# Vision tower: last normalisation scaled one turn later, soft attention's output by tile parity, its first projections inside the last expert chunk

## The chip, the cores and the metric

The kernel runs on one core of one Trainium2 chip. The metric is the device time of one execution in microseconds (us), lower is better; the time of a kernel is the median of its runs.

## The reference, cut to what matters

128 images of 96 x 96 become 128 x 64 tokens of width 64, which pass through four residual blocks. What is computed, in short:

```python
h = tokens(x) @ W + b                                   # wavelet maps, resized
h = h + relu(sigmoid_attention(layernorm(h)) @ Wo)      # 8 heads
h = h + top2_of_8_experts(layernorm(h))                 # gelu, "ffn" of level 0
# "soft" block (level 1 attention)
xn = layernorm(h)
q, k, v = xn @ Wq + bq, xn @ Wk + bk, xn @ Wv + bv
a = softmax(q @ k.T / 64) @ v
y = relu(batchnorm(a @ Wl + bl))                        # mean, variance over all tokens
h = h + (y + xn)
# dense experts of level 1
xn = layernorm(h)
w = softmax(mean_over_images(xn) @ Wr + br)
h = h + weighted_sum_of_8_experts(xn, w)                # each: relu, relu, linear
```

## The kernel before, in words

The tokens lie in `h` as 64 tiles of 128 rows (two images of 64 tokens) by 64 columns. A chunk is 4 tiles, so every stage loops over 16 chunks. The five engines have each their own program, written out chunk by chunk, and meet in semaphores. Nothing plans the order at run time: it is the order of the calls in each engine's program. A ring of six PSUM banks (`BankRing`, filled in by `plan_ring`) fixes which bank each product uses; a product may start when the engine that empties the bank has emptied its use six places before. Bank 6 takes the transposed activations and bank 7 the sums.

Every chunk of every block needs a layer normalisation, numbered n = 0 to 63 (16 for each of four blocks). One normalisation is: statistics on VectorE (DVE), an inverse root on GpSimd (POOL), the scaling, a half-precision high part on ScalarE (ACT, `high_part`), its low part on POOL (`low_part`), the transposition of both on TensorE (PE, `turn16`) and the copy out of PSUM on ACT (`x16_out`). `norms_at(t)` gives the norms whose statistics are taken in turn t; `scales_at` and `turns_at` are the same list one and two turns later. Turns 16 to 31 are the chunks of the expert stage, turns from 32 on are turns of the soft stage.

**Expert stage** (`moe_body`, chunk c): PE makes the first products of chunk c+1 (`moe_up`), folds the sum of chunk c-1 (`moe_fold`) and makes the second products of chunk c (`moe_down`, four, in two halves). DVE weighs each (`weigh`), POOL sums the four (`expert_sum`) and DVE adds the folded sum to `h` (`add_experts`); only then can the next block's statistics of that chunk be taken.

**Soft stage**: in turn i PE turns norm 32+i if one is due, makes the scores of chunk i+1 (`soft_scores`), the projections of chunk i+2 (`soft_proj`), the output of chunk i-1 (`soft_out`) and the transposition of the probabilities of chunk i (`soft_turn_p`). The loop starts at i = -2. `soft_out` makes eight 64 x 64 products, first the four of the even tiles, then, behind a wait of PE on its own semaphore `out_even`, the four of the odd ones.

**Dense normalisation** (norms 48 to 63), a loop over i. Turn i on DVE is `scale_dense(i-2)` (L1472), `centre(i)` (L1450 adds the attention to `h`, L1453 sums it, L1458 subtracts the mean into `xn`) and `variance(i-1)` (L1465). ACT makes `apply_bn(i+1)` (L989), `x16_out(i-3)` (L793), `high_part(i-2)` (L793 into `xcat`) and `square(i)` (L998). POOL makes `low_part(i-2)` (L688) and `root_dense(i-1)` (L770, then the power L642). PE makes `bn_back(i+1)` (eight 64 x 64 products with the identity, L1549) and `dense_turn(i-2)`: `turn16` (L1656) and four products that sum the features (L1972) into bank 7. `xn` and `xcat` have four buffers: `centre(c)` waits for `feat_done`, the feature sum of chunk c-4:

```python
if c >= 4:
    dve.wait_ge(n_split, n - 3)
    dve.wait_ge(feat_done, c - 3)
```

After this loop the gate is computed and the dense experts run over the 16 chunks.

## Time and profile before

| what | value |
|---|---|
| median of 3 runs | 678.37 us (677.95 to 684.18) |
| profiled execution | 678.05 us |
| its span | 676.3 us |
| busy: PE, DVE, ACT, POOL | 550.6, 391.4, 398.5, 289.3 us |
| TensorE's mean granted clock | 0.854 of full speed |

The span goes from the first to the last recorded instruction; 1.75 us of the execution lie around it. The stages in the span, by eye from the timeline: tokens to about 120, sigmoid attention to 285, expert stage to 442, soft stage to 497, batch norm to 500, dense normalisation to 565, gate and dense experts to the end. A busy share says how much of the time an engine works, not what it waits for; for that the timeline and the waits are read.

### The profile page before, as it was taken

The page shows a single profiled execution, that of the slowest core. Times are in us where ns is not written, and L with a number is a line of the kernel's source. Part 1 is how long each engine was busy: PE and PEld are TensorE (multiplying, and loading weights), DVE is VectorE, ACT ScalarE, POOL GpSimd, SP SyncE. Part 2 cuts the span into 40 slices and gives each one's busy share as a digit, 9 for nine tenths or more (in the row PEclk, how much of TensorE's full clock was granted, in tenths as well). Part 3 has the DMA queues.
Part 4 walks back from the last instruction along what each step waited for, and adds up shares of the span by engine and source line. Part 5 has one row for each costly group of instructions (what it writes and reads, how often), then busy time and mean ns, then how long its engine had stood idle before and what let it go on. Part 6 is the DMA issues. An engine that isn't in the chain of part 4 may idle for free.

```text
span 676.3 us, 14647 instructions
## 1 busy us (share of the span) xinstructions
PE 550.6 (81%) x5451; PEld 308.7 (46%) x5451; DVE 391.4 (58%) x1094; ACT 398.5 (59%) x730; POOL 289.3 (43%) x502
## 2 busy tenths in 40 slices
PE   4573357876899999869999999769957767999996
PEld 1141126453577777323333334458735653433332
DVE  1342654466555767229788777656745562565555
ACT  2134675795688878956767777347724544355541
POOL 9304333215466655366666677642215542600000
PEclk9866755898999999979999999769955556799999
DMA  9561111000000003032243433000000000010011
GB/s 212 127 155 31 32 44 47 20 1 2 1 3 3 2 17 117 1 99 92 68 157 94 145 119 116 0 2 2 4 1 1 1 2 1 8 24 19 21 25 32
DMA packets 45718, 31.30 MB, mean 46 GB/s; under 512 B 34160, under 2 KB 35920, under 8 KB 45648
## 3 DMA queue, kind: packets, MB, share of 16 engines
q1 hardware_dynamic: 44592, 29.68, 16.2%
q0 software_dynamic: 1056, 0.68, 0.6%
q8 instruction: 44, 0.72, 0.5%
q14 instruction: 26, 0.21, 0.1%
HBM read 25.90 MB, written 4.46 MB: 45 GB/s over the span
## 4 chain that ended last, share of the span: by engine, by line
PE 57%; DVE 14%; ACT 10%; POOL 8%; issue 7%; SPq 3%; DMA 1%; DVEq 0%; POOLq 0%; ACTq 0%
PE bank L1549 51%; POOL rstd L642 4%; ACT x16all L793 3%; ACT arena L909 2%; PE bank L1656 2%; SPq L577 2%; ACT xn L829 1%; DVE xn L1458 1%; POOL late L725 1%; PE bank L1663 1%; PE bank L2036 1%; DVE x32all L1218 1%; POOL xcat L688 1%; DVE xn L1472 1%; DVE xn L1211 1%
## 5 line engine op out<-in xcount | busy, mean ns | idle before, releaser
L1549 PE MATMUL bank<-x16all,whi 128*128 128x512 f16 (+1 forms) x320 | 112.4, 385 | 5.5 <-ACT arena L909 2.5
L1549 PE MATMUL bank<-x16all,wlo 128*128 128x512 f16 (+1 forms) x320 | 111.1, 380 | 0.0
L793 ACT ACTIVATE x16all<-bank 128x512 f16<-128x512 f16 x64 | 68.0, 1062 | 71.9 <-PE bank L1656 71.5
L909 ACT ACTIVATE arena<-bank,b1c,wscale 128x512 f32<-128x512 f32 x128 | 90.7, 783 | 10.2 <-PE bank L1549 10.2
L725 POOL TENSOR_TENSOR late<-late 128x512 f32<-128x512 f32 x48 | 60.9, 1270 | 53.5 <-DVE late L1347 53.5
L1656 PE MATMUL bank<-ident,xcat 128*128 128x128 f16 x256 | 31.0, 258 | 52.8 <-POOL xcat L688 49.3
L1549 PE MATMUL bank<-arena,w 128*64 128x512 f32 x256 | 64.8, 621 | 4.5 <-DVE late L1347 4.3
L642 POOL TENSOR_TENSOR rstd<-rstd,minus_half 128x4 f32<-128x4 f32 x64 | 65.2, 1019 | 5.0
L1235 DVE COPY arena<-bank 128x512 f32<-128x512 f32 x80 | 52.5, 686 | 25.6 <-PE bank L1549 25.5
L688 POOL TENSOR_TENSOR xcat<-xn,xcat 128x256 f16<-128x256 f32 x64 | 43.2, 681 | 49.0 <-ACT xcat L793 49.0
L1549 PEld LDWEIGHTS bank<-x16all,whi 128*128 128x128 f16 (+1 forms) x320 | 29.7, 105 | 70.5 <-ACT arena L909 24.2
L1347 DVE SCALAR_TENSOR_TENSOR late<-bank,cols,stage 128x512 f32<-128x512 f32 x64 | 46.2, 738 | 25.7 <-issue 14.0
L1656 PEld LDWEIGHTS bank<-ident,xcat 128*128 128x128 f16 x256 | 19.2, 113 | 79.3 <-POOL xcat L688 55.9
L1549 PE MATMUL bank<-arena 128*64 128x64 f32 (+2 forms) x1056 | 51.5, 237 | 0.1
L868 ACT ACTIVATE arena<-bank,sig_scale 128x512 f32<-128x512 f32 x64 | 39.3, 691 | 19.4 <-PE bank L1549 19.4
L793 ACT ACTIVATE arena<-bank 128x512 f32<-128x512 f32 (+1 forms) x56 | 31.9, 591 | 28.1 <-PE bank L1549 27.9
L1523 DVE SCALAR_TENSOR_TENSOR stage<-bank,neg_t,x32all 128x512 f32<-128x512 f32 x64 | 43.6, 745 | 4.0 <-PE bank L1549 2.0
L1014 ACT ACTIVATE arena<-bank,t 128x512 f32<-128x512 f32 x64 | 39.3, 687 | 8.3 <-PE bank L1549 8.2
L665 POOL TENSOR_TENSOR rstd<-mv,ln_eps 128x4 f32<-128x4 f32 x48 | 9.9, 206 | 79.6 <-DVE mv L1199 65.8
L1549 PE MATMUL bank<-whi,x16all 128*64 128x256 f16 (+2 forms) x448 | 41.0, 240 | 0.0
L1549 PEld LDWEIGHTS bank<-arena 128*64 128x64 f32 (+2 forms) x1056 | 37.9, 141 | 6.8 <-issue 2.5
L1549 PE MATMUL bank<-arena,x32all 64*64 64x256 f32 x512 | 34.5, 400 | 7.8 <-DVE arena L1235 7.8
(225 smaller groups left out, 1043.7 us busy)
## 6 DMA issues: line engine op xcount, KB each, us to landing
stage<-expert_weights SPq DMA_DIRECT2D x128, 128.0 KB, 2.9
stage<-in_x_dram SPq DMA_DIRECT2D x8, 576.0 KB, 5.4
tokens<-late SPq DMA_DIRECT2D x8, 256.0 KB, 2.3
h<-tokens SPq DMA_DIRECT2D x8, 256.0 KB, 3.1
out_dram<-h SPq DMA_DIRECT2D x16, 128.0 KB, 2.0
arena<-in_L_ffn_W_dram SPq DMA_DIRECT2D x2, 256.0 KB
x32all<-in_L_attn_Wo_dram SPq DMA_DIRECT2D x2, 128.0 KB, 5.1
w<-in_L_ffn_W_dram POOLq DMA_DIRECT2D x1, 256.0 KB, 7.3
```

What stands on the lines that cost most here:

```text
L642: return nc.gpsimd.tensor_tensor(dst, src, minus_half_like(src), ALU.pow)
L688: nc.gpsimd.tensor_tensor(xcat[:, n % 4, :, D:2 * D], xn[:, :, n % 4, 0, :], xcat[:, n % 4, :, 0:D], ALU.subtract).then_inc(n_split, 1)
L725: nc.gpsimd.tensor_tensor(y[:, 0, :], y[:, 0, :], y[:, k, :], ALU.add).then_inc(tree_step, 1)
L793: return nc.scalar.activation(dst, src, ACT.Copy)
L868: nc.scalar.activation(dst, bank_of(ck, "att", name)[:, :], func, scale=sig_scale[:, 0:1]).then_inc(act_emptied, 1)
L909: nc.scalar.activation(gbuf[:, ck.u, e, :], bank_of(ck, "up", f"e{e}")[:, :], ACT.Gelu, bias=b1c[:, e:e + 1], scale=scale_of(wscale, "W1") ...
L1014: nc.scalar.activation(dst, bank_of(ck, stage, f"p{k}")[:, :], ACT.Relu, bias=bias).then_inc(act_emptied, 1)
L1235: v.tensor_copy(dst, bank_of(ck, "att", name)[:, :]).then_inc(dve_emptied, 1)
L1347: v.scalar_tensor_tensor(out=prod[:, ck.u, k, :], in0=bank_of(ck, "down", f"k{k}")[:, :], scalar=cols[:, 48 + k:49 + k], in1=bw[:, ck.u, k ...
L1523: v.scalar_tensor_tensor(out=h2w[:, ck.u, k, :].rearrange("p (b f) -> p b f", f=S), in0=bank_of(ck, "two", f"p{k}")[:, :].rearrange("p (b ...
L1549: return mm(out, lhsT, rhs, start=start, stop=stop)
L1656: last = nc.tensor.transpose(d[:, P * t:P * t + P], xcat[:, n % 4, t, :], ident16[:, :])
```

## The change

Four things are changed.

1. **Dense normalisation.** `scale_dense`, `low_part`, `high_part` and `dense_turn` of a chunk come at turn i-3 where they came at i-2, and `x16_out` at i-4 where it came at i-3; the loop has one more turn. The root of a chunk still comes at i-1.
2. **`bn_back`** makes two 128 x 128 transpositions in place of eight products with the identity. The clearing of bank 7 (`clear_bank7`) is gone; the first feature product starts the sum instead.
3. **`soft_out`** takes even and odd tiles in turn, each with its own half of the rows and of the output's partitions, with no wait in between.
4. **The entry to the soft stage.** The projections of soft chunks 0 and 1 and the scores of chunk 0 move into the two halves of the last expert chunk, before its second products; DVE's `soft_v` and `soft_shift` for them move there as well, and the loop starts at i = 0. `add_experts` and `moe_fold` of the last chunk come at i = 0, and norm 47 has its statistics in turn 33 where it had them in turn 32, so its transposition comes at i = 3.

```diff
@@ def norms_at(t):
-    return [CHUNKS - 1 + t] if t <= 2 * CHUNKS else []
+    if t >= 2 * CHUNKS:
+        return [3 * CHUNKS - 1] if t == 2 * CHUNKS + 1 else []
+    return [CHUNKS - 1 + t]
@@ POOL, dense normalisation
-            for i in range(CHUNKS + 2):
-                if i >= 2:
-                    low_part(i - 2 + 3 * CHUNKS)
+            for i in range(CHUNKS + 3):
+                if i >= 3:
+                    low_part(i - 3 + 3 * CHUNKS)
                 if 1 <= i <= CHUNKS:
                     root_dense(Chunk(i - 1, 0, i - 1, False))
@@ ACT, soft stage
-            for i in range(-2, CHUNKS + 1):
-                if 0 <= i < CHUNKS:
+            soft_qk(Chunk(0, 0, 0, False))
+            soft_qk(Chunk(1, 1, 1, False))
+            soft_exp(Chunk(0, 0, 0, False))
+            for i in range(CHUNKS + 1):
+                if i < CHUNKS:
@@ ACT, dense normalisation
-                if i >= 3:
-                    x16_out(i - 3 + 3 * CHUNKS, bank[6])
-                if 2 <= i < CHUNKS + 2:
-                    high_part(i - 2 + 3 * CHUNKS)
+                if i >= 4:
+                    x16_out(i - 4 + 3 * CHUNKS, bank[6])
+                if 3 <= i < CHUNKS + 3:
+                    high_part(i - 3 + 3 * CHUNKS)
@@ DVE, moe_body
+                if not has(ck, 1):
+                    soft_v(Chunk(0, 0, 0, False))
                 weigh(ck, 0)
...
                 for n in norms_at(t):
                     statistics(n)
+                if not has(ck, 1):
+                    soft_shift(Chunk(0, 0, 0, False))
+                    soft_v(Chunk(1, 1, 1, False))
                 weigh(ck, 2)
@@ DVE, dense normalisation
-            for i in range(CHUNKS + 2):
-                if i >= 2:
-                    scale_dense(i - 2)
+            for i in range(CHUNKS + 3):
+                if i >= 3:
+                    scale_dense(i - 3)
@@ PE, moe_body
                     if more:
                         for e in range(4):
                             moe_up(nx, 4 * half + e)
+                    else:
+                        if half:
+                            soft_scores(c0)
+                        soft_proj((c0, c1)[half])
@@ PE, soft_out
-                for t2 in (0, 1):
-                    if t2 == 1:
-                        wait_apart(pe, out_even, ck.c + 1)
...
+                for at in range(0, 256, 64):
+                    for t2 in (0, 1):
+                        half = slice(64 * t2, 64 * t2 + 64)
+                        last = fmm(bk[half, at:at + 64], vv[half, ck.c % 3, at:at + 64], pT[half, at:at + 64])
+                last.then_inc(ring_full, 1)
@@ PE, bn_back
-                for t in range(CT):
-                    for e2 in (0, 1):
...
+                for th in (0, 1):
+                    last = nc.tensor.transpose(bank_of(ck, "back", "y")[:, P * th:P * th + P], yT[:, c % 2, P * th:P * th + P],
+                                               ident)
@@ PE, dense normalisation
             bn_back(0)
-            clear_bank7()
-            for i in range(CHUNKS + 2):
+            for i in range(CHUNKS + 3):
                 if i + 1 < CHUNKS:
                     bn_back(i + 1)
-                if i >= 2:
-                    dense_turn(i - 2)
+                if i >= 3:
+                    dense_turn(i - 3)
```

`plan_ring` follows the new order of the products.

DVE at the entry of the dense normalisation, before:

```order
L1450 TENSOR_TENSOR h<-h,bank0 128x256
L1453 TENSOR_REDUCE rsum<-h 128x4
L1458 SCALAR_TENSOR_TENSOR xn<-rsum,h 128x4x64
L1450 TENSOR_TENSOR h<-h,bank1 128x256
L1453 TENSOR_REDUCE rsum<-h 128x4
L1458 SCALAR_TENSOR_TENSOR xn<-rsum,h 128x4x64
L1465 TENSOR_REDUCE rsum<-x32all 128x4
L1472 TENSOR_TENSOR xn<-xn,rstd 128x4x64
L1450 TENSOR_TENSOR h<-h,bank2 128x256
L1453 TENSOR_REDUCE rsum<-h 128x4
L1458 SCALAR_TENSOR_TENSOR xn<-rsum,h 128x4x64
```

and with the change (lines 13 further down: L1463, L1466, L1471 are `centre`, L1478 is `variance`, L1485 is `scale_dense`):

```order
L1463 TENSOR_TENSOR h<-h,bank0 128x256
L1466 TENSOR_REDUCE rsum<-h 128x4
L1471 SCALAR_TENSOR_TENSOR xn<-rsum,h 128x4x64
L1463 TENSOR_TENSOR h<-h,bank1 128x256
L1466 TENSOR_REDUCE rsum<-h 128x4
L1471 SCALAR_TENSOR_TENSOR xn<-rsum,h 128x4x64
L1478 TENSOR_REDUCE rsum<-x32all 128x4
L1463 TENSOR_TENSOR h<-h,bank2 128x256
L1466 TENSOR_REDUCE rsum<-h 128x4
L1471 SCALAR_TENSOR_TENSOR xn<-rsum,h 128x4x64
L1478 TENSOR_REDUCE rsum<-x32all 128x4
L1485 TENSOR_TENSOR xn<-xn,rstd 128x4x64
```

The scaling of chunk 0 stands behind the centring of chunk 2 and the variance of chunk 1, where it stood ahead of them; from there on each scaling has one more chunk's root ahead of it.

PE in the last expert chunk, before; `arena,w2` are the second products, `ident16,xcat` is `turn16` of norm 44, `consts,late` the fold of chunk 14, and the last row is the start of soft chunk 0's projections:

```order
L1549 MATMUL bank1<-arena,w2 64x512 x2
L1549 MATMUL bank2<-arena,w2 64x512 x2
L1549 MATMUL bank3<-arena,w2 64x512 x2
L1656 MATMUL bank6<-ident16,xcat 128x128 x4
L1549 MATMUL bank7<-consts,late 128x64 x4
L1549 MATMUL bank4<-arena,w2 64x512 x2
L1549 MATMUL bank5<-arena,w2 64x512 x2
L1549 MATMUL bank0<-x16all,whi 64x256 x2
```

and with the change; `wlo,x16all 64x64` is the end of soft chunk 0's projections, `x32all` its scores, and the rows behind them are chunk 1's projections, with the fold of chunk 14 and the last two second products behind those:

```order
L1562 MATMUL bank4<-wlo,x16all 64x64 x2
L1562 MATMUL bank5<-arena,w2 64x512 x2
L1562 MATMUL bank0<-arena,w2 64x512 x2
L1669 MATMUL bank6<-ident16,xcat 128x128 x4
L1562 MATMUL bank1<-x32all 64x64 x8
L1562 MATMUL bank2<-x16all,whi 64x256 x2
L1562 MATMUL bank2<-x16all,wlo 64x256 x2
L1562 MATMUL bank3<-x16all,whi 64x256 x2
```

The first two second products stand behind the projections of soft chunk 0, and the fold and the last two behind its scores and chunk 1's projections.

## Rows read from the trace of the kernel before

**Rows 1.** Windows (busy us, PEclk) of two stretches: soft and dense normalisation.

```profile
460.00:487.00 27.00, 26.32 (x584) 21.40 (x584) 20.67 (x61) 20.04 (x52) 6.13 (x10) 1.00 0.02 4
504.00:531.00 27.00, 19.27 (x217) 15.90 (x216) 15.48 (x37) 12.58 (x28) 12.44 (x20) 0.50 0.01 2
```

**Rows 2.** Waits, 508.2 to 555.4 us: total, times, longest.

```profile
DVE xn L1472 <- POOL rstd L642: 18.3, 13, 1.4
```

**Rows 3.** Timeline of one dense-normalisation turn: start, us, engine, line, operation [idle before].

```profile
522.78 0.43 DVE L1472 TENSOR_TENSOR xn<-xn,rstd 128x256 f32<-128x256 f32 x1 [1.41 <-POOL rstd L642]
...
523.24 0.42 ACT L793 ACTIVATE xcat<-xn 128x256 f16<-128x256 f32 x1 [0.77 <-DVE xn L1472]
...
523.73 0.67 POOL L688 TENSOR_TENSOR xcat<-xn,xcat 128x256 f16<-128x256 f32 x1 [0.99 <-ACT xcat L793]
524.03 0.65 DVE L1458 SCALAR_TENSOR_TENSOR xn<-rsum,h 128x256 f32<-128x256 f32 x1
...
524.46 0.61 PE L1656 MATMUL bank<-ident,xcat 128*128 128x128 f16 x4 [0.93 <-POOL xcat L688]
524.61 0.41 DVE L1465 TENSOR_REDUCE rsum<-x32all 128x4 f32<-128x256 f32 x1
524.71 0.42 ACT L998 ACTIVATE x32all<-xn 128x256 f32<-128x256 f32 x1 [1.06 <-DVE xn L1458]
...
524.99 1.12 PE L1972 MATMUL bank<-consts,xn 128*64 128x64 f32 x8
...
525.10 0.20 POOL L770 TENSOR_SCALAR rsum<-rsum 128x4 f32<-128x4 f32 x1 [0.70 <-DVE rsum L1465]
525.38 1.01 POOL L642 TENSOR_TENSOR rstd<-rsum,minus_half 128x4 f32<-128x4 f32 x1
525.53 0.57 ACT L793 ACTIVATE x16all<-bank 128x512 f16<-128x512 f16 x1
...
526.42 0.43 DVE L1472 TENSOR_TENSOR xn<-xn,rstd 128x256 f32<-128x256 f32 x1 [1.41 <-POOL rstd L642]
```

**Rows 4.** Timeline at both ends of the same loop.

```profile
501.96 2.07 PE L1923 MATMUL bank<-zero,ones 1*128 1x512 f32 x2
502.15 0.42 DVE L1450 TENSOR_TENSOR h<-h,bank 128x256 f32<-128x256 f32 x1 [1.92 <-PE bank L1549]
...
559.50 0.41 DVE L1465 TENSOR_REDUCE rsum<-x32all 128x4 f32<-128x256 f32 x1
```

**Rows 5.** Timeline of two pairs of a DVE operation with two SBUF inputs beside POOL.

```profile
226.97 0.67 POOL L688 TENSOR_TENSOR xcat<-xn,xcat 128x256 f16<-128x256 f32 x1 [0.90 <-ACT xcat L793]
227.01 0.77 DVE L1281 SCALAR_TENSOR_TENSOR lg<-lg,logits 128x128 f32<-128x128 f32 x1
...
306.78 1.06 POOL L642 TENSOR_TENSOR rstd<-rstd,minus_half 128x4 f32<-128x4 f32 x1
307.64 0.29 DVE L1281 SCALAR_TENSOR_TENSOR lg<-lg,logits 128x128 f32<-128x128 f32 x1
```

**Rows 6.** Timeline of PE in a soft turn: output, transposition, scores.

```profile
488.36 0.96 PE L1549 MATMUL bank<-pT,x32all 64*64 64x64 f32 x16
...
489.25 0.44 PE L1899 MATMUL bank<-consts,x32all 128*128 128x128 f32 x2
...
489.62 0.68 PE L1549 MATMUL bank<-x32all 64*64 64x64 f32 x16
```

**Rows 7.** Timeline from the last expert chunk into the soft stage.

```profile
431.79 1.97 PE L1549 MATMUL bank<-consts,late 128*128 128x64 f32 x8 [1.32 <-POOL late L725]
...
432.05 0.42 ACT L793 ACTIVATE xcat<-xn 128x256 f16<-128x256 f32 x1 [0.94 <-DVE xn L1211]
...
440.36 1.26 POOL L725 TENSOR_TENSOR late<-late 128x512 f32<-128x512 f32 x1
...
455.81 0.61 PE L1656 MATMUL bank<-ident,xcat 128*128 128x128 f16 x4 [2.38 <-POOL xcat L688]
...
460.11 0.68 PE L1549 MATMUL bank<-x32all 64*64 64x64 f32 x16
```

More of the change, by code:

```diff
@@ L1402, in soft_stats @@
                 v.bn_stats(bst[:, ck.c, :], aoT[:, ck.c, :]).then_inc(bn_stat, 1)
-            for i in range(-2, CHUNKS + 1):
+            all_chunks(dve, moe_body, 4)
+            for i in range(CHUNKS + 1):
                 if 0 <= i < CHUNKS:
@@ L1850, in moe_body @@
                     (route_and_turn, turn_second)[half](ck.c + CHUNKS, turns_at(ck.c + CHUNKS))
[L1852 to L1856 removed]
+            c0, c1 = Chunk(0, 0, 0, False), Chunk(1, 1, 1, False)
             def soft_proj(ck):
@@ L1893, in soft_scores @@
                 last.then_inc(ring_full, 1)
+            for e in range(4, E):
+                moe_up(c0, e)
+            pe.wait_ge(s_wp, 16 * len(POOL_LOADS))
+            all_chunks(pe, moe_body, 4)
             def soft_turn_p(ck):
@@ L1971, in dense_turn @@
                 for t in range(CT):
-                    last = mm(bank[7][0:D, 0:S], xn[:, t, n % 4, 0, :], fold, start=False, stop=False, skip_group_check=True)
+                    last = fmm(bank[7][0:D, 0:S], xn[:, t, n % 4, 0, :], fold, start=(c == 0 and t == 0),
+                               stop=(c == CHUNKS - 1 and t == CT - 1))
                 last.then_inc(feat_done, 1)
             bn_back(0)
-            clear_bank7()
-            for i in range(CHUNKS + 2):
+            for i in range(CHUNKS + 3):
                 if i + 1 < CHUNKS:
                     bn_back(i + 1)
-                if i >= 2:
-                    dense_turn(i - 2)
+                if i >= 3:
+                    dense_turn(i - 3)
             dense_one(c0, 2)
```

37 lines of the change are left out of this document (11 added, 26 removed).

## The prediction

> **What bounds the kernel now.** I read the page's 40 slices first, for stages in which PE is not full: there are two behind the expert stage. The windows [rows 1] set them apart: from 460 to 487 us PE is busy 26.32 of 27.00 us at a granted clock of 1.00 (2.4 GHz), so the soft loop is bound by PE; from 504 to 531 us no engine is full (PE 19.27, DVE 15.48, POOL 12.44 of 27.00) and the clock is 0.50 (1.2 GHz), so the dense normalisation is bound by a loop of waits. The waits name it: DVE's scaling stood 18.3 us before 13 starts, 1.4 each, all for POOL's power [rows 2]. The timeline of one turn shows the loop [rows 3]: scaling at 522.78, variance from 524.61 to 525.02, POOL's L770 at 525.10, its power from 525.38 to 526.39, next scaling at 526.42. A turn takes 3.64 us: 2.24 of DVE's five operations and 1.40 in which DVE waits for the root of the variance that it has just made. The last variance starts at 559.50 and the first centring at 502.15 [rows 4]: 57.35 us, the largest thing that the change touches.
>
> **Dense normalisation.** With the scaling one turn later, DVE asks for a root that was made a turn ago, so the 1.40 goes. All other operations of a turn stay, in number and size, but for PE's. What is late next? Floors of a turn:
> - DVE alone: 2.24 and a gap of 0.03, 2.27 us.
> - POOL alone: 0.67 + 0.28 + 1.01 and gaps, 2.0 us.
> - A loop over two turns, by the four buffers of xn. The mean subtraction of chunk c (L1458) releases the square (+0.68), behind it on ACT stand apply_bn and x16_out (+0.82), then high_part (+0.50, estimated from x16_out's own 0.57 and ACT's overlap), low_part on POOL (+0.49), the transposition (+0.73), the feature sum (+0.53), and its end (1.12, and 0.06 to release) frees the buffer for L1458 of chunk c+2. All but the estimate are differences of starts in [rows 3]. The sum is 4.93, or 2.47 us a turn. Before, the feature sum of chunk c-4 came in turn c-2 and was never waited for; now it comes in turn c-1. The way over POOL (variance +0.58, L770 +0.49, power +0.28 and 1.01, low_part +0.05, then 0.73 + 0.53 + 1.18) gives 4.85, or 2.43.
>
> I take 2.47, with PE at 1.2 GHz as in all 27 us of [rows 1]. From centre(0) to variance(15): turn 0 has three operations (1.37), turns 1 and 2 four each (1.90), then 13 turns of 2.47 (32.1), and 0.34 from the scaling in the last one: 37.6 where it was 57.35, so -19.7. The clearing of bank 7 (2.07 at 501.96, [rows 4]) stood between bn_back(0) and bn_back(1); that DVE no longer waits for the second behind it is in this sum. Two transpositions for eight products let centre(0) start earlier: the two take 0.44 at 2.4 GHz [rows 6], some 0.7 at 1.2 GHz by the ratio of the clocks, against the 1.12 that the feature sum's eight records take; -0.45. The bounds of this piece are 0 and -0.7, and in the loop bn_back stands beside waits and costs nothing. At the end low_part(14) now stands behind the root of chunk 15 on POOL (0.28 + 1.01 and gaps), and PE's last two rounds move with it: +1.4. Sum -18.8. Bounds: 2.27 a turn gives 2.6 more, 3.64 (nothing gained in the loop) leaves 3.6 of it.
>
> One thing can lengthen DVE's operations. L1458 takes 0.65 beside POOL's low_part and ends 0.29 behind it [rows 3]; at 226.97 a 0.29 operation of DVE with two SBUF inputs takes 0.77 and ends behind the low_part that started 0.04 before it. But in the power that starts at 306.78 the same line of DVE takes 0.29 [rows 5]. So low_part holds DVE's two-input operations up and the power doesn't. In the new loop the power lies beside DVE's scaling, which has two SBUF inputs, and low_part still meets L1458. I price the power at nothing and keep 0.65 for L1458. The Trainium skill (SBUF — State Buffer, "Who interferes with whom") says that a DVE instruction with two SBUF inputs contends with a GpSimd instruction that reads SBUF, and that the first one holds the port pair for its whole length. For low_part the trace agrees; for the power [rows 5] speak against it. By the rule the scaling would again wait for the power to end, and nearly all of the gain would be gone; this is the third rival.
>
> **Soft output.** A steady turn is 2.68 us: (489.62 - 460.11) / 11 [rows 6, 7]. PE is full in it. The output takes 0.89 to the next start, sixteen records of 0.96 in all, with a wait between its halves; the scores, sixteen records of the same 64 x 64 shape in alternating halves with no wait, take 0.68 [rows 6]. I price the new output like the scores: 0.28 less, on PE's own path, in 11 turns -3.1. DVE and ACT are busy 20.67 and 20.04 of 27.00 us [rows 1], so each has over 0.6 us free in a turn and 2.40 is within reach. Two outputs in the run-out lie on the chain at 1.2 GHz, 0.35 each: -0.7. Together -3.8; bounds 0 (another engine takes over at 2.68) and -5.
>
> **Entry to the soft stage.** Here the change costs. PE waits for POOL in the last expert chunk, and the fold of chunk 14 starts at 431.79 [rows 7]. Now the scores of soft chunk 0 stand ahead of the fold, and they need ACT's copies of q and k, which ACT's program has behind the high part of norm 45: 432.05 + 0.42, two copies 1.02, so 433.6. Then scores 1.1 and projections 1.4 at 1.2 GHz (PE has idled 3 us; the fold's 1.97 for eight records shows that level), so the fold starts at 436.1, 4.3 late. DVE has a shift and a soft_v (1.3) ahead of the third weighing. The last expert sum, at 440.36 before, comes at about 445.5: +5.1. In return two projections and one scores round (some 3.3) are already made when the loop starts. Norm 47's transposition (455.81, [rows 7]) goes one turn further back: turn 2 has none, turn 3 has. I lay the turns out with the durations above and get the scores of chunk 4 at 460.5 to 462.0, depending on the clock, where they stood at 460.11 [rows 7]: I take +1.2. Bounds: -1 (PE at 2.4 GHz throughout) and +5.1 (nothing given back).
>
> **Sum.** -18.8 - 3.8 + 1.2 = -21.4. The span of 676.3 becomes 654.9, and with the 1.75 around it 656.65. The profiled execution (678.05) lies 0.3 below the median of the runs (678.37), which is less than I can claim: 656.7 us. A change within 1% (6.8 us) could hardly be told from none with this kernel.
>
> **Rivals.**
> 1. The dense normalisation runs at 2.4 GHz. For it: PE's 19.27 of 27.00 us [rows 1] become nearly all of a turn of 2.47. Against it: these are many small operations, and at 72% busy the clock stayed at 0.50. Then DVE is the bound, 2.27 a turn (-2.6), the run-out costs 0.5 less, and the first dense products, which start at 1.2 GHz now, gain some 2: 651.6. Chance 0.22.
> 2. low_part and L1458 block each other. If L1458 starts first, low_part waits, the feature sum comes 0.3 late, and the next L1458 stands 0.7 for it; every second turn is lengthened, 2.9 a turn in the mean. 13 x 0.43 = 5.6 more: 662.3. For it: both meet in [rows 3]. Against it: a shift by a few tenths parts them. Chance 0.20.
> 3. The power blocks the scaling, so that a turn is 3.5: 13 x 1.03 = 13.4 more, 670. [Rows 5] speak against it. Chance 0.05.
> 4. Slower: the entry. PE's program puts the scores of chunk 0, which wait for ACT, ahead of the fold, on which DVE's sum, the next norm, its root and the last sum hang. If nothing of the 5.1 is given back and the late norm 47 adds a whole turn like the one from its transposition to the next scores (455.81 to 460.11, 4.3), it costs 9.4. The dense stage gives 50.9 - 13 T (57.35 + 0.45 - 1.4 less the 5.5 outside the 13 turns); that falls below 9.4 when T is over 3.2. At T = 3.64 and with no gain in the soft turns the time is 683.9; at 3.9 it is over 1% slower. For it: the wait for ACT is sure. Against it: T would have to stay where the removed wait put it. Chance 0.03.
>
> **How the numbers follow.** My forecast, 652 to 661 by itself, has 0.50; rivals 1 to 4 have 0.22, 0.20, 0.05 and 0.03. The range takes in 1 and 2 with their spread: 648 to 665. Faster by over 1% (below 671.6): the forecast, rivals 1 and 2, and most of rival 3, less 0.03 for what I haven't seen: 0.93. Within 1%: 0.05. Slower: 0.02.
>
> **What would show it.** Right: in the dense normalisation the wait of the scaling for the power is gone, the period of the power is 2.3 to 2.6 us, and DVE's new wait is L1458 for PE's feature sum; the soft scores repeat every 2.4 us; the fold of chunk 14 starts 4 us after the high part of norm 45 ends. Wrong: a power every 2.9 us or more, an L1472 of 1 us beside the power (rival 3), a clock of 1.00 between 505 and 540 us (rival 1), or a soft turn still at 2.68. The forecast as a whole is wrong if the stretch from the first centring to the last variance isn't between 33 and 44 us.

## The result and the profile after

The changed kernel takes 655.78 us (median of 4 runs, 652.53 to 658.33); the ratio to the kernel before, whose runs were repeated beside it (median 680.75 us of 4), is 0.963 with a 95% interval of 0.956 to 0.970. The profiled execution took 655.94 us with a span of 653.2 us, 23.1 us less than before; the medians of the repeated runs lie 25.0 apart.

Two windows of the changed kernel, with the columns of [rows 1]:

```profile
460.00:487.00 27.00, 26.01 (x592) 22.11 (x594) 20.36 (x61) 20.51 (x52) 7.45 (x12) 0.94 0.01 4
...
504.00:531.00 27.00, 21.73 (x142) 14.82 (x140) 22.64 (x56) 18.81 (x43) 21.31 (x33) 0.56 0.00 1
```

The soft stage still belongs to PE. In the dense normalisation DVE went from 15.48 to 22.64 us and POOL from 12.44 to 21.31: the same work in less time. The clock went from 0.50 to only 0.56. DVE's waits in this stage, 504 to 537 us (total, times, longest), where [rows 2] had 18.3 us for the power:

```profile
DVE xn L1471 <- PE bank L1562: 3.6, 5, 0.8
```

The scaling (now L1485) waits no more; the mean subtraction (now L1471) waits for the feature sum, five times. Two turns of the loop, as in [rows 3] (L1478 is the variance, L776 and L648 are the root, L799 both of ACT's copies, L1669 the transposition, L1562 the feature sum):

```profile
508.58 0.67 POOL L694 TENSOR_TENSOR xcat<-xn,xcat 128x256 f16<-128x256 f32 x1 [0.26 <-ACT xcat L799]
508.75 0.78 DVE L1471 SCALAR_TENSOR_TENSOR xn<-rsum,h 128x256 f32<-128x256 f32 x1 [0.78 <-PE bank L1562]
...
509.57 0.42 ACT L1007 ACTIVATE x32all<-xn 128x256 f32<-128x256 f32 x1 [1.06 <-DVE xn L1471]
...
510.33 1.01 POOL L648 TENSOR_TENSOR rstd<-rsum,minus_half 128x4 f32<-128x4 f32 x1
510.38 0.58 ACT L799 ACTIVATE x16all<-bank 128x512 f16<-128x512 f16 x1
...
510.86 0.41 ACT L799 ACTIVATE xcat<-xn 128x256 f16<-128x256 f32 x1
...
511.11 0.42 DVE L1471 SCALAR_TENSOR_TENSOR xn<-rsum,h 128x256 f32<-128x256 f32 x1
511.34 0.72 POOL L694 TENSOR_TENSOR xcat<-xn,xcat 128x256 f16<-128x256 f32 x1
...
512.12 0.61 PE L1669 MATMUL bank<-ident,xcat 128*128 128x128 f16 x4 [0.53 <-POOL xcat L694]
...
512.65 1.12 PE L1562 MATMUL bank<-consts,xn 128*64 128x64 f32 x8
...
513.91 0.78 DVE L1471 SCALAR_TENSOR_TENSOR xn<-rsum,h 128x256 f32<-128x256 f32 x1 [0.78 <-PE bank L1562]
```

Follow the loop through xn's buffers from 508.75: square at 509.57, copy at 510.38, rounding at 510.86, low part at 511.34, transposition at 512.12, feature sum at 512.65, mean subtraction of the next chunk but one at 513.91. That is 5.16 us for two turns. Counted from one L1463 to the next, one takes 3.0 us with the wait and one 2.15 without. The mean subtraction takes 0.78 us beside the low part and 0.42 when it starts in the power (511.11 to 511.53, the power 510.33 to 511.34); the low part that starts before this one ends takes 0.72 instead of 0.67.

Both ends of the loop, as in [rows 4], and the way from its end to the features:

```profile
500.08 0.42 DVE L1463 TENSOR_TENSOR h<-h,bank 128x256 f32<-128x256 f32 x1 [1.49 <-PE bank L1960]
...
536.95 0.41 DVE L1478 TENSOR_REDUCE rsum<-x32all 128x4 f32<-128x256 f32 x1
...
539.86 0.60 ACT L799 ACTIVATE x16all<-bank 128x512 f16<-128x512 f16 x1 [1.62 <-PE bank L1669]
...
540.35 0.41 ACT L799 ACTIVATE xcat<-xn 128x256 f16<-128x256 f32 x1
...
540.84 0.68 POOL L694 TENSOR_TENSOR xcat<-xn,xcat 128x256 f16<-128x256 f32 x1 [0.31 <-ACT xcat L799]
...
541.63 0.63 PE L1669 MATMUL bank<-ident,xcat 128*128 128x128 f16 x4
...
542.30 0.60 ACT L799 ACTIVATE x16all<-bank 128x512 f16<-128x512 f16 x1 [1.54 <-PE bank L1669]
...
545.05 0.22 DVE L1505 TENSOR_SCALAR feat<-bank 64x64 f32<-64x64 f32 x1 [4.06 <-PE bank L1562]
```

From 500.08 to 536.95 are 36.87 us. Behind the last variance the turns come at 2.44 us by a chain of their own: copy, rounding, low part, transposition, next copy (539.86 to 542.30).

The entry and a soft turn, as in [rows 7] and [rows 6]: scores of chunk 0, fold of chunk 14, the last expert sum, scores of chunk 4, then output, transposition and scores of a late turn.

```profile
435.37 1.12 PE L1562 MATMUL bank<-x32all 64*64 64x64 f32 x16 [3.00 <-ACT x32all L953]
...
437.85 1.97 PE L1562 MATMUL bank<-consts,late 128*128 128x64 f32 x8
...
447.03 1.26 POOL L731 TENSOR_TENSOR late<-late 128x512 f32<-128x512 f32 x1
...
461.31 0.69 PE L1562 MATMUL bank<-x32all 64*64 64x64 f32 x16
...
488.14 0.68 PE L1562 MATMUL bank<-pT,x32all 64*64 64x64 f32 x16
...
488.75 0.44 PE L1916 MATMUL bank<-consts,x32all 128*128 128x128 f32 x2
...
489.12 0.68 PE L1562 MATMUL bank<-x32all 64*64 64x64 f32 x16
```

The output takes 0.68 where it took 0.96. Scores(0) stood 3.00 us for ACT's q and k, and the fold behind them.

### The profile page after: what moved, and what is told of

Same layout as the page of the kernel before. It is cut to its first block, busy times and chain, and to the rows that moved or that the text cites. A ratio compares the mean times of both kernels' runs of the same rounds, so it can differ in the third digit from the quotient of the medians.

```text
span 653.2 us, 14195 instructions
## 1 busy us (share of the span) xinstructions
PE 532.5 (82%) x5225; PEld 293.6 (45%) x5225; DVE 389.5 (60%) x1094; ACT 397.4 (61%) x730; POOL 290.7 (45%) x502
## 4 chain that ended last, share of the span: by engine, by line
PE 60%; DVE 11%; ACT 9%; issue 8%; POOL 8%; SPq 3%; DMA 1%; DVEq 0%; POOLq 0%; ACTq 0%
PE bank L1562 53%; ACT x16all L799 4%; POOL rstd L648 3%; PE bank L1669 3%; ACT arena L915 2%; POOL xcat L694 2%; SPq L583 2%; PE bank L1676 1%; POOL late L731 1%; PE bank L2041 1%; DVE x32all L1227 1%; ACT xn L835 1%; DVE xn L1220 1%; DVE late L1356 1%; DMA stage<-in_x_dram 1%
## 5 line engine op out<-in xcount | busy, mean ns | idle before, releaser
L1562 PE MATMUL bank<-x16all,whi 128*128 128x512 f16 (+1 forms) x320 | 112.0, 384 | 5.5 <-ACT arena L915 2.5
L799 ACT ACTIVATE x16all<-bank 128x512 f16<-128x512 f16 x64 | 68.1, 1064 | 77.7 <-PE bank L1669 77.3
L1562 PE MATMUL bank<-x16all,wlo 128*128 128x512 f16 (+1 forms) x320 | 110.8, 379 | 0.0
L1562 PE MATMUL bank<-arena,w 128*64 128x512 f32 x256 | 65.0, 621 | 4.8 <-DVE late L1356 4.7
L648 POOL TENSOR_TENSOR rstd<-rstd,minus_half 128x4 f32<-128x4 f32 x64 | 65.2, 1020 | 5.0
L1669 PE MATMUL bank<-ident,xcat 128*128 128x128 f16 x256 | 29.2, 246 | 44.8 <-POOL xcat L694 40.8
L1562 PEld LDWEIGHTS bank<-x16all,whi 128*128 128x128 f16 (+1 forms) x320 | 29.7, 104 | 69.2 <-ACT arena L915 23.2
L1669 PEld LDWEIGHTS bank<-ident,xcat 128*128 128x128 f16 x256 | 18.0, 108 | 74.5 <-POOL xcat L694 51.3
L1562 PE MATMUL bank<-arena 128*64 128x64 f32 (+2 forms) x1056 | 51.4, 237 | 0.1
L799 ACT ACTIVATE arena<-bank 128x512 f32<-128x512 f32 (+1 forms) x56 | 31.8, 590 | 31.1 <-PE bank L1562 30.8
L1562 PE MATMUL bank<-arena,x32all 64*64 64x256 f32 x512 | 35.4, 409 | 7.8 <-DVE arena L1244 7.8
L1562 PE MATMUL bank<-whi,x16all 128*64 128x256 f16 (+2 forms) x448 | 41.7, 242 | 0.0
L1562 PE MATMUL bank<-wlo,x16all 128*64 128x256 f16 (+2 forms) x448 | 41.3, 241 | 0.0
```

What stands on the lines that cost most here:

```text
L648: return nc.gpsimd.tensor_tensor(dst, src, minus_half_like(src), ALU.pow)
L799: return nc.scalar.activation(dst, src, ACT.Copy)
L1562: return mm(out, lhsT, rhs, start=start, stop=stop)
L1669: last = nc.tensor.transpose(d[:, P * t:P * t + P], xcat[:, n % 4, t, :], ident16[:, :])
```

## Where each run spends its time

Runs of one kernel differ by several us, and much of that arises ahead of anything that was changed: the fold of chunk 13 starts at 422.9 to 427.9 us in the traces below. So I compare stretches within a trace, each from one start to the next, which add up to the span. In us (behind the gate all have another 98 to 99.4):

| kernel | median | ratio to before | start of fold(13) | fold(13) to scores(5) | scores(5) to (15) | scores(15) to centre(0) | centre(0) to variance(15) | variance(15) to features | features to end of gate | clock 504-531 |
|---|---|---|---|---|---|---|---|---|---|---|
| before | 680.75 | 1 | 423.44 | 39.36 | 26.82 | 12.53 | 57.35 | 6.05 | 11.92 | 0.50 |
| changed | 655.78 | 0.963 [0.956, 0.970] | 425.34 | 39.68 | 24.10 | 10.96 | 36.87 | 8.10 | 10.00 | 0.56 |
| dense_only | 658.88 | 0.974 [0.968, 0.980] | 427.49 | 39.36 | 26.82 | 12.51 | 35.81 | 8.00 | 10.36 | 0.68 |
| no_shift | 672.88 | 0.990 [0.985, 0.994] | 423.59 | 39.08 | 24.00 | 10.95 | 55.58 | 6.04 | 11.85 | 0.50 |
| old_out | 658.72 | 0.968 [0.962, 0.974] | 423.32 | 39.92 | 26.84 | 12.31 | 36.83 | 7.74 | 10.78 | 0.69 |
| old_entry | 657.28 | 0.965 [0.959, 0.972] | 427.86 | 38.62 | 24.00 | 10.94 | 37.31 | 8.08 | 10.28 | 0.56 |
| old_back | 651.19 | 0.959 [0.952, 0.965] | 423.73 | 39.07 | 24.00 | 11.39 | 34.69 | 8.68 | 9.66 | 0.88 |
| feat_first | 657.19 | 0.973 [0.965, 0.981] | 423.27 | 39.01 | 24.00 | 10.95 | 33.93 | 8.99 | 12.39 | 0.82 |
| warm | 651.01 | 0.963 [0.955, 0.970] | 422.85 | 39.01 | 24.00 | 10.95 | 33.65 | 7.79 | 10.15 | 0.96 |
| fold_first | 654.01 | 0.961 [0.954, 0.967] | 423.01 | 36.41 | 24.00 | 10.95 | 36.88 | 8.09 | 10.22 | 0.63 |
| high_first | 651.71 | 0.955 [0.948, 0.961] | 423.66 | 39.00 | 24.00 | 10.96 | 35.10 | 7.12 | 10.79 | 0.69 |
| three | 645.00 | 0.946 [0.941, 0.951] | 425.10 | 36.29 | 24.10 | 10.95 | 33.51 | 7.11 | 9.66 | 0.96 |
| four | 642.99 | 0.943 [0.937, 0.949] | 425.09 | 36.13 | 24.00 | 10.95 | 31.84 | 7.04 | 11.06 | 0.98 |
| five | 649.47 | 0.955 [0.949, 0.960] | 427.93 | 36.32 | 24.09 | 10.96 | 31.87 | 10.55 | 11.66 | 0.91 |

The ratios hold each kernel against runs of before on the same chip. The medians of different rows partly come from different chips, and each stretch from one trace, so two medians 4 or 5 us apart are no proof by themselves: where the intervals of the ratios overlap, I rest on the stretches. By its ratio no_shift is the same as before within 2%; for dense_only, feat_first and warm a gain of more than 2% over before is unclear, the runs of before on their chip going from 673.04 to 683.29 us.

Four kernels run the changed program unaltered from centre(0) to the features: changed, old_out, old_entry and fold_first. Their loops take 36.83 to 37.31 us with a clock of 0.56 to 0.69. That is the spread against which the others are read.

Two kernels, old_out and old_back, put one form of products back but leave out the clearing of bank 7 that before has with it. Their output is wrong (relative error 0.16, cause not looked into), so they serve for their times only and are no kernels to use.

## The experiments

**One part alone, and all but one part.** First the later scaling alone, in the kernel before:

```diff
-                if i >= 2:
-                    scale_dense(i - 2)
+                if i >= 3:
+                    scale_dense(i - 3)
```

and with it `low_part`, `high_part`, `x16_out` and `dense_turn`, as in the change.

> The kernel before with the later scaling of the dense normalisation alone (ScalarE's and GpSimd's steps and TensorE's turn moved with it); soft stage and its entry as before. Theory (the prediction's step, 18.8 us of gain there): centre(0) to variance(15) falls from 57.4 to about 37 us, turns of 2.4 to 2.5 us, and the whole run is 16 to 22 us shorter than before, ratio 0.967 to 0.976. Rival A, the soft part and its entry carry a good part of the gain: this kernel is no more than 12 us shorter, ratio over 0.982. Rival B, the two stages share the gain through TensorE's clock (a soft stage without pauses leaves the clock high for the normalisation): the turns here are nearer 2.6 us, centre(0) to variance(15) 39 us or more.

Centre(0) to variance(15) fell to 35.81 us, the ratio to 0.974. So this edit alone carries most of the gain; rival A is out (its bound of 0.982 lies outside the interval [0.968, 0.980]). Rival B had the sign wrong: this loop is shorter without the other edits than with them, and the clock higher (0.68 against 0.56), although its first turn still has the clearing (2.97 us to the second centring, 1.25 in the changed kernel).

The reverse, the changed kernel with the scaling back at i - 2:

> The changed kernel with the scaling back at one turn after the variance; soft stage, its entry and the two whole turns back as changed. Theory: the dense normalisation has its old round again, turns of 3.6 us, centre(0) to variance(15) 55 to 57.5 us; only the soft stage's turns (2.40 us) and about 1 us of its run-out stay, so the run is 2 to 5 us shorter than before, ratio 0.992 to 0.997, and some 19 us longer than the changed kernel. Rival (whole turns back in bn_back also shorten the round): turns under 3.5 us and a ratio under 0.985.

The old loop came back (13 turns of 3.63 us, 55.58 in all). The soft stage kept its 24.00 us. The ratio 0.990 lies a little under what I expected: besides the turns of the soft stage, its run-out gives 1.6 us and the missing clearing 1.7, in the first turn (1.26 us to the second centring, 2.98 before).

**The soft output** as before in the changed kernel: even tiles, a wait, odd tiles.

> The changed kernel with the soft output as before: all even tiles first, then a wait for TensorE's own even tiles, then the odd ones. Theory (the prediction's 0.28 us a turn): scores(5) to scores(15) takes 26.5 to 27.1 us instead of 24.1, turns of 2.68 us instead of 2.40, output products 0.96 us instead of 0.68, and the run is 2 to 4.5 us longer than the changed kernel. Rival (the turns fell because the loop's start and its order of work changed, not the output): scores(5) to scores(15) stays within 0.7 us of 24.1.

26.84 us, turns of 2.68: the output edit is the whole of the shorter turn. It also gives 1.35 us in the run-out (12.31 against 10.96), by one trace.

**The entry** as before in the changed kernel (loop from -2, no projections in the last expert chunk):

> The changed kernel with the entry to the soft stage as before: projections and scores of the first soft chunks after the last expert chunk, two more turns of the soft loop. Theory (the changed entry gives back what it costs, within 1 us): from scale(45) to scores(5) this takes as long as in the changed kernel within 1 us (33.6 us before, 33.9 with the changed entry), although the fold of chunk 14 comes some 4 us earlier again; the run is within 2.5 us of the changed kernel. Rival A (the entry was worth what its idle gaps suggest): 3 us or more longer. Rival B (it cost what the late sum of the experts suggests): 3 us or more shorter.

38.62 us from fold(13) to scores(5), against 39.00 to 39.68 in the six kernels that have both the new entry and the new output, unaltered. So the changed entry costs 0.4 to 1.1 us, against a spread of 0.7 among the six. Both rivals, of 3 us, are out.

**Why the entry gives nothing.** In the last expert chunk:

```diff
-                    else:
-                        if half:
-                            soft_scores(c0)
-                        soft_proj((c0, c1)[half])
+                    elif not half:
+                        soft_proj(c0)
                     if half == 1 and has(ck, -1):
                         moe_fold(later(ck, -1))
+                    if half == 1 and not more:
+                        soft_scores(c0)
+                        soft_proj(c1)
```

> The changed kernel with moe_fold(14) ahead of scores(0) and the second projections in the last expert chunk. Theory (the fold of chunk 14 was late because it stands behind products that wait for ScalarE's soft_qk, 3.0 us of wait): the fold comes 3.5 to 4.5 us earlier against scale(45), the last sum of the experts 2 to 5 us earlier, scores(5) 0.5 to 2.5 us earlier against scale(45); the run is 0 to 2.5 us shorter than the changed kernel. Rival (what sets scores(5) is TensorE's own queue, which holds the same work in both orders): fold and sum earlier, scores(5) within 0.5 us.

Fold(14), scores(0) and the last expert sum of that run:

```profile
431.37 1.41 PE L1562 MATMUL bank<-consts,late 128*128 128x64 f32 x8 [1.32 <-POOL late L731]
...
433.05 1.12 PE L1562 MATMUL bank<-x32all 64*64 64x64 f32 x16 [0.27 <-ACT x32all L953]
...
442.03 1.26 POOL L731 TENSOR_TENSOR late<-late 128x512 f32<-128x512 f32 x1
```

The fold starts 8.36 us behind fold(13), where the changed kernel has 12.51. It lies in PE's wait for ACT, of which 0.27 is left of 3.00, and costs nothing. The last sum is 2.7 us earlier and scores(5) 2.6 us or more. With that order the new entry is worth 2.2 us against the old one (36.41 against 38.62), instead of costing.

**What bounds the dense normalisation now.** In `dense_turn`, the feature sum ahead of the transposition:

```diff
-                turn16(n, bank[6])
+                pe.wait_ge(n_scaled, n + 1)
                 for t in range(CT):
...
+                turn16(n, bank[6])
```

> The changed kernel with TensorE's sums of the features ahead of the four 16-bit turns in each turn of the dense normalisation (they need xn scaled, not xcat split). Theory: the changed kernel's round of 5.15 us for two turns goes through the four buffers of xn, because centre(c) waits for the features of c-4, which stand behind the rounding, the low part and the turns. Taken out of it, centre's wait on TensorE's centring products no longer ends late, the turns fall to 2.2 to 2.3 us (VectorE is busy 21.7 of 27 us, that is 2.0 us a turn; GpSimd 1.7), centre(0) to variance(15) is 34 to 35.5 us instead of 36.9, and the run is 1 to 3 us shorter than the changed kernel. Rival: GpSimd's low part and VectorE's instructions hold each other up and that sets the round; then the turns stay at 2.40 to 2.45 us and centre (0.78 us beside the low part, 0.42 alone) goes on alternating.

L1471 never waited again and took 0.42 us in each turn; most turns fell to 2.14 us (one took 3.03, with the scaling waiting 0.57 us for the root) and the loop to 33.93. So the forecast's loop was what bound. But the run as a whole is no shorter. The clock was at 0.53 from 531 to 545 us, over the end of the stage and the first dense products:

```profile
504.00:531.00 27.00, 18.91 (x170) 13.79 (x168) 25.61 (x61) 20.90 (x47) 23.49 (x37) 0.82 0.01 2
531.00:545.00 14.00, 11.85 (x58) 6.11 (x58) 3.16 (x13) 6.96 (x15) 4.53 (x7) 0.53 0.00 1
```

The 2.9 us of the loop are lost behind it: 0.9 up to the features and 2.4 up to the end of the gate. The clock isn't the only cause. The gate's first product needs the copy of the last transposition, which with this order comes behind the features instead of ahead of them; run four below shows that price at full clock.

**The clock, by itself.** Four products that nobody reads, in the time in which PE waits for the low part:

```diff
+                pe.wait_ge(x16_ready, n)
+                for _ in range(4):
+                    mm(bank[6][:, 256:512], ident16[:, :], whi[:, 0:256], start=True, stop=True)
                 turn16(n, bank[6])
```

> The changed kernel with four extra 256-column products in each turn of the dense normalisation, ahead of TensorE's wait for the low part, into a part of the bank that nobody reads. They change no result. Theory (the clock in that stage is a consequence of how busy TensorE is, 0.56 granted with 5.6 us of matmul in 27): with them the granted clock there is over 0.9, the 16-bit turns take about 0.28 us instead of 0.56 and the features and centring products half, the round through xn's buffers is 0.8 to 1.0 us per two turns shorter, the turns 2.1 to 2.2 us, centre(0) to variance(15) 32 to 35 us, the run 2 to 5 us shorter than the changed kernel. Rival: the extra products stand in TensorE's way and the clock stays low: each turn gains 0.2 to 0.9 us, the run is 3 to 12 us longer.

```profile
504.00:531.00 27.00, 22.97 (x223) 16.77 (x222) 24.33 (x61) 20.94 (x48) 23.61 (x37) 0.96 0.01 2
531.00:545.00 14.00, 11.96 (x97) 6.41 (x94) 3.38 (x14) 7.82 (x17) 4.37 (x6) 1.00 0.00 1
```

The clock rose to 0.96, and with work added the loop is 3.2 us shorter. The medians differ by 4.8 us (651.01 against 655.78), but the ratios to before are alike, 0.963 and 0.963: the loop's gain is shown by the traces, a gain of the whole run isn't by these two kernels. The transpositions took 0.40 us instead of 0.61 (I had expected 0.28) and the loop 33.65.

The change itself took work from PE: in `bn_back`, two transpositions for eight products. With the eight back in place:

> The changed kernel with eight products with the identity in bn_back, as before, in place of two 128 x 128 transpositions; the clearing of bank 7 stays out. Theory (the dense normalisation's clock follows how busy TensorE is): the eight products add 0.3 to 0.6 us of work a turn to a TensorE that waits anyway, the granted clock of the stage is higher than the changed kernel's 0.56 (0.65 to 0.9, as in the run with the later scaling alone), the turns are VectorE's 2.15 us for most of the stage, and centre(0) to variance(15) is 35 to 36.5 us, that is 0.5 to 2 us less than the changed kernel's 36.9. Rival (the eight products stand in the round through xn's buffers and the clock stays at 1.2 GHz): turns of 2.6 us or more, centre(0) to variance(15) 38 us or more.

```profile
504.00:531.00 27.00, 21.31 (x329) 17.38 (x330) 24.27 (x61) 20.36 (x46) 23.14 (x37) 0.88 0.01 3
```

A clock of 0.88, 34.69 us instead of 36.87 (36.83 to 37.31 in the four kernels with the changed stage), a median of 651.19; the ratios' intervals, [0.952, 0.965] and [0.956, 0.970], overlap. So the part of the change that saves PE's work and 0.43 us ahead of the loop costs some 2 us inside it. That the clock is the way there rests on the two windows and on warm, which changes nothing but idle products.

**The end of the stage.** ACT's rounding ahead of its copy:

```diff
-                if i >= 4:
-                    x16_out(i - 4 + 3 * CHUNKS, bank[6])
                 if 3 <= i < CHUNKS + 3:
                     high_part(i - 3 + 3 * CHUNKS)
+                if i >= 4:
+                    x16_out(i - 4 + 3 * CHUNKS, bank[6])
```

> The changed kernel with ScalarE's 16-bit rounding (high_part of i-3) ahead of the copy of the turned tile (x16_out of i-4) in the dense normalisation. Theory: the copy of 0.49 us stands in the round through xn's buffers, and at the end of the stage it makes a chain of its own (copy 0.49, rounding 0.49, low part 0.7, turns 0.6 to 0.75, copy: 2.44 us for each of the last turns). With the rounding first the round is 4.66 us for two turns at 1.2 GHz, centre(0) to variance(15) 35 to 36.5 us instead of 36.9, and variance(15) to the read of the features 5.6 to 7 us instead of 8.1 (in every run so far 7.7 or more with the later scaling); the run is 2 to 4.5 us shorter than the changed kernel. Rival (the late root of chunk 15, which stands behind the low part on GpSimd, sets the end of the stage): variance(15) to the features stays at 7.5 us or more.

Two turns with the wait take 4.90 us (5.16 before this edit, 4.66 expected), the loop 35.10, the end 7.12 (a tenth over the expected 7), and the two stretches together are 2.8 us shorter (the medians 4.1, with overlapping ratios): the copy stood in both chains. How much of it is the clock, 0.69 against 0.56, isn't separated; old_out had 0.69 too and no shorter loop.

**Together.**

> The changed kernel with three edits together: moe_fold(14) ahead of scores(0), ScalarE's rounding ahead of the copy, and four extra 256-column products a turn on TensorE. Theory: they touch different stretches or different terms, so they add up: fold(13) to scores(5) about 36.5 us (changed kernel 39.7), centre(0) to variance(15) VectorE's floor of 2.15 us a turn, 33 to 34 us (36.9), variance(15) to the features 5.5 to 7 us (8.1); median 643 to 649 us, faster than every kernel so far. Rival (the gains overlap, since the extra products already take TensorE out of the round): no more than 2 us below the run with the extra products alone, 649 to 651 us.

645.00 us, as expected, and the gain over the changed kernel, 10.8 us, is near the sum of the three single ones (1.8, 4.8 and 4.1 by medians). By stretches only part adds up. In the loop warm gave 3.2 us and high_first 1.8, but together they give 3.4 (33.51 us): its turns are at DVE's 2.15, which warm alone had reached, as forecast. The end gave 1.0 (7.11, a tenth over the expected range), the entry 3.4. With the feature sum ahead as well:

> As the three edits, and the sums of the features ahead of the extra products and the 16-bit turns. Theory: VectorE sets the turn (2.15 us in both the run with the features first and the one with the extra products), so this changes nothing in the turns; at the end of the stage the features no longer wait for the last rounding, low part and turns, and variance(15) to the read of the features falls to 4 to 5.5 us if TensorE's queue is not full; the run is 0.5 to 2 us shorter than with three edits. Rival: TensorE's turns of chunk 14 stand ahead of the features of 15 anyway (9.0 us with the features first alone): no gain.

The expectation was wrong in both halves. The end did not fall (7.04), but the turns did, from 2.15 to 2.06 us: the mean subtraction starts 0.45 us behind the sum (L1466), where it started 0.55 us behind it in three. Even at 2.4 GHz the features had come 0.1 us late in each turn. The rival was right about the end. And of the loop's 1.67 us the gate takes back 1.40 (11.06 against 9.66, at clocks of 0.99 and 1.00): the extra products and the last transposition now stand behind the features, its copy starts at 535.82, 0.77 us behind the read of the features, and the gate's first product, which waits for it, at 536.58. At 642.99 us, ratio 0.943 [0.937, 0.949], this is the lowest median of the study, but three on the same chip (0.946 [0.941, 0.951]) can't be told from it.

**The late root.** In four, this is the way from variance(15), at 528.01, to the last scaling:

```profile
529.19 0.67 POOL L694 TENSOR_TENSOR xcat<-xn,xcat 128x256 f16<-128x256 f32 x1
529.95 0.25 POOL L776 TENSOR_SCALAR rsum<-rsum 128x4 f32<-128x4 f32 x1
530.28 1.01 POOL L648 TENSOR_TENSOR rstd<-rsum,minus_half 128x4 f32<-128x4 f32 x1
...
531.32 0.89 DVE L1485 TENSOR_TENSOR xn<-xn,rstd 128x256 f32<-128x256 f32 x1 [1.18 <-POOL rstd L648]
```

The root stands behind a low part. I put it ahead, in that turn only:

> As the run called four, with GpSimd's root of chunk 15 ahead of the low part of chunk 13 (only there). In four the read of the features comes 7.0 us after variance(15): the root starts 1.94 us after variance(15), behind the root of 14 and the low part of 13, and the last scaling, 0.88 us beside the low part of 14, starts 3.3 us after variance(15). Theory A, this late root sets the end of the stage: root(15) starts about 1.2 us after variance(15), scaling(15) 0.7 to 0.9 us earlier, and variance(15) to the features is 5.8 to 6.5 us. Theory B, TensorE's queue (turns of 13 and 14, the extra products and two dense products of 0.77 us ahead of the last features, all behind low parts that now come later) sets it: 7.0 to 7.6 us, no gain. The median stays within 2 us of four's 643.0 in both.

The root started 1.30 us behind the variance and the scaling 2.85 instead of 3.31. But two low parts came later, and PE:

```profile
534.69 0.40 PE L1671 MATMUL bank<-ident,xcat 128*128 128x128 f16 x4 [1.84 <-POOL xcat L694]
...
536.40 1.12 PE L1564 MATMUL bank<-consts,xn 128*64 128x64 f32 x8
...
538.28 0.63 PE L1671 MATMUL bank<-ident,xcat 128*128 128x128 f16 x4
...
540.57 1.12 PE L1564 MATMUL bank<-consts,xn 128*64 128x64 f32 x8
541.72 0.22 DVE L1507 TENSOR_SCALAR feat<-bank 64x64 f32<-64x64 f32 x1 [6.81 <-PE bank L1564]
```

PE stood 1.84 us for the low part, and behind that gap its feature sums take 1.12 us, those of 1.2 GHz (0.68 in four). The end took 10.55 us, 3.5 more than in four. Of these, 1.6 had arisen by the start of the first feature sum behind the gap (5.23 us behind the variance, 3.66 in four), through the later low parts; the other 1.9 come after it, at 1.2 GHz. Theory A is out. Theory B had the right place, PE's queue, but foresaw at most 0.6 us of loss. Both had the median within 2 us of four's; at 649.47 us it is 6.5 higher (ratio 0.955 against 0.943).

## Why the prediction was right, point by point

The forecast was 656.7 us, 21.4 less. The difference of the two spans, by the stretches of the table: 1.90 + 0.32 - 2.72 - 1.57 - 20.48 + 2.05 - 1.92 - 0.68 = -23.1 (the last term is the stretch behind the gate).

- **Dense normalisation, -18.8: measured -18.9** (-20.48 for the loop, -0.43 of the -1.57 for the earlier centring, +2.05 for the end). The wait for the root went, and the one that took its place is the one named. Two sizes inside the loop were off, in opposite directions. At 1.2 GHz it takes 5.16 us for two turns, not 4.93: the mean subtraction takes 0.78 beside the low part, not 0.65; the low part takes 0.72 in the turn between, so the transposition starts 0.05 later; and from the end of the feature sum to the next mean subtraction are 0.14, not 0.06. And the clock was not at 1.2 GHz throughout: it was 0.93 from 516 to 520 us, and only 5 of the turns took about 3 us, so that 13 turns have a mean of 2.44 (forecast 2.47; 5.16 throughout would have made 2.58). That the two misses cancel to 0.03 is luck. DVE's own floor is 2.06 (run four), not 2.27, for which I had counted the mean subtraction as always blocked.
- **The end of the stage, +1.4: measured +2.05.** I had counted what moves behind the root of chunk 15. What sets it is the chain with ACT's copy ahead of the rounding, 2.44 a turn; high_first, with that order turned round, was 1.0 shorter.
- **The earlier centring, -0.45.** old_back, without the two transpositions, is 0.43 longer there. I had priced the two at 0.7 us "by the ratio of the clocks", which would make 0.88 of 0.44; the trace shows 0.69 at 1.2 GHz, so the number was right and its reason wrong.
- **Soft output, -3.8: measured -4.1**, of which 2.72 in ten turns, 0.28 in the one before scores(5) if that one gained as much, and 1.14 in the run-out where I had 0.7. The run-out isn't cleanly split: old_out puts 1.35 on the output and old_back 0.43 on the earlier centring, together 0.2 more than the 1.57 measured.
- **Entry, +1.2: measured +0.6** (0.32 with that turn's 0.28 added back; 0.56 between old_out and before, which share the old output). The fold's +4.3 was 4.16 and the last sum's +5.1 was 4.77, by the same cause. That nearly all of it is given back came out too. This is counted up to scores(5). At the forecast's own mark, scores(4), the changed kernel is 0.70 ahead of before, not 1.2 behind (35.97 against 36.67 from fold(13)), and the eleven turns from there give 1.70, not 3.1: the first of them takes 3.71 us, at 1.2 GHz (its output 1.12), behind PE's wait of 2.38 for norm 47's low part, which before stood one turn earlier. The sum of both terms, -2.4 by either mark, is what the trace supports (forecast -1.9); the split depends on the mark, and scores(5) is the steadier one (39.00 to 39.68 in six kernels, where scores(4) goes from 35.22 to 36.61).
- **Behind the features, nothing: measured -2.6.** This was missing. The gate is 1.92 us shorter. It takes 11.85 us with the old scaling and 9.66 to 12.39 with the later one, so it is no fixed gain of the change. It follows the clock granted in this stretch: 11.92 and 11.85 us at 0.79 (before, no_shift), 10.78 at 0.85 (old_out), 10.79 at 0.87 (high_first), 10.36 at 0.91 (dense_only), 10.28 at 0.92 (old_entry), 10.22 and 10.15 at 0.93 (fold_first, warm), 10.00 at 0.95 (changed) and 9.66 twice at 1.00 (three, old_back). The three kernels with the features ahead of the transpositions lie above that line, for the reason given with run four: 12.39 at 0.78, 11.66 at 0.94, 11.06 at 0.99. The remaining 0.68 lies within the spread of that stretch over all runs.
- **The start, +1.90,** lies ahead of every changed instruction and within what the runs show there.

So the mechanism was right and the sum good to 1.7 us of 23. That it is so near is in part luck: +1.90 of run-to-run spread and -2.6 behind the features cancel in large part. The nearness of 656.7 to the measured median of 655.78 is luck too, since the median of before came out 2.4 us higher when it was repeated (680.75 against 678.37).

Of the rivals, the first (2.4 GHz, 651.6 us) is true of a short part of the changed kernel (0.93 from 516 to 520 us) and of most of warm's loop. Against it I had set that the clock stayed at 0.50 in the row of before (PE 71% busy there, not 72); four idle products a turn were enough to change that. The second (mutual blocking) foresaw that every second turn is lengthened, and in the stretches at 1.2 GHz they are, 3.01 against 2.14 us, 2.58 in the mean and not 2.9. But the loop through the buffers does that; the blocking is the 0.13 and 0.05 in it. The third is dead: in the power the mean subtraction, with its two SBUF inputs, took 0.42, its shortest time. In the changed kernel and in [rows 5] the DVE operation starts in the power and ends behind it; dense_only has one that lies wholly inside (first two lines):

```profile
511.20 1.02 POOL L642 TENSOR_TENSOR rstd<-rsum,minus_half 128x4 f32<-128x4 f32 x1
511.63 0.42 DVE L1458 SCALAR_TENSOR_TENSOR xn<-rsum,h 128x256 f32<-128x256 f32 x1
...
507.07 0.42 DVE L1471 SCALAR_TENSOR_TENSOR xn<-rsum,h 128x256 f32<-128x256 f32 x1
507.14 1.22 POOL L648 TENSOR_TENSOR rstd<-rsum,minus_half 128x4 f32<-128x4 f32 x1
```

The Trainium skill (SBUF — State Buffer, "Who interferes with whom") would have had it wait for the power's end; here low_part blocks and the power doesn't. The other way round it may hold: in feat_first (last two lines) a power that starts 0.07 us behind a mean subtraction takes 1.22 us instead of 1.01. That is one case. The fourth came to 0.6 us of its 9.4.

## What to carry to other kernels

When a wait is removed from a loop over several engines, write down the next loop through the buffers, with the differences of starts, before pricing the gain; then look at what stands in that loop only by the order of the program (a copy ahead of a rounding, transpositions ahead of a sum, a fold behind products that wait). Three such orders and four idle products were worth 12.8 us here by the medians (655.8 to 643.0; ratios 0.963 and 0.943). Two of the orders paid, the fold's and the rounding's; the features ahead won 1.7 us in the loop and lost 1.4 in the gate, so follow what moves behind the stage as well. Where PE is not the bound but lies in the loop, saving its work can cost time, and filling its waits can gain some, so read the granted clock beside every variant and behind the stage too.

## What the runs showed of the hardware

**Less work for PE, a lower clock, more time.** Over 504 to 531 us the changed kernel was granted 0.56 (0.56 to 0.69 in the four kernels with the same stage), with eight products in bn_back 0.88, with four extra products 0.96. PE's busy time in those windows (21.73, 21.31, 22.97 of 27.00) doesn't tell them apart, since the same instruction takes longer at the lower clock: the feature sums 1.12 against 0.68 us. The Trainium skill (TensorE: Matmul & The Clock Gate, "What's actually happening") says that the throttled rate is the default and that activity releases it; these rows agree. I had cited the low clock of before as a fixed surrounding; it was a variable that the change moved.

**A gap and the clock behind it.** In five, PE's wait of 1.84 us was followed by 0.40 us of products, another wait of 0.69 and then, from 536 to 542 us, by a clock of 0.50 to 0.54. From the first feature sum there to the read of the features are 5.32 us, where four, at 1.00, took 3.38.

**Low part and two-input operations.** The mean subtraction takes 0.42 us alone or inside the power, 0.78 when it starts 0.17 us behind a low part of 0.67 (changed kernel); the scaling 0.41 to 0.43 alone and 0.88 or 0.89 when it starts 0.06 or 0.07 behind a low part (three, four).

What stays open: the gate's 1.9 us go with the clock of their stretch in eleven traces, but no run changed the clock there alone. Why a kernel with the unaltered stage gets 0.56 once and 0.69 another time isn't known. And whether the fastest kernel's end can be shortened by giving PE less to do there wasn't tried.
